# Four-layer graph network: where the biases of the projections are added

**Profiler page.** How to read it: one execution, slowest core, us unless ns; L and a number is a source line. 1 busy time by engine, 2 the same in 40 slices (tenths; PEclk the granted TensorE clock), 3 DMA queues, 4 the chain that set the end, 5 groups by cost and what they waited for, 6 DMA issues and landing times.

```text
span 2096.0 us, 37604 instructions
## 1 busy us (share of the span) xinstructions
PE 1704.5 (81%) x10730; PEld 1384.6 (66%) x10730; DVE 1543.6 (74%) x4844; ACT 1099.5 (52%) x2248; POOL 1443.3 (69%) x1482
## 2 busy tenths in 40 slices
PE   3878888788588988887399898998638899898986
PEld 2657666676467767676376676775427777777775
DVE  7865666766577877786488787887858877878875
ACT  3346645555677667765465555553453444445442
POOL 6777777777577777773777776770277777777771
PEclk9556565755599999999699999999855555555555
DMA  5232323323133333433434343341153444444430
GB/s 151 58 85 55 85 55 89 87 55 88 50 98 102 101 105 95 130 103 87 139 88 115 112 115 112 115 116 57 61 152 110 116 114 114 112 114 116 113 113 26
DMA packets 157259, 204.66 MB, mean 98 GB/s; under 512 B 46644, under 2 KB 122407, under 8 KB 156924
## 3 DMA queue, kind: packets, MB, share of 16 engines
q0 software_dynamic: 53376, 123.02, 21.7%
q1 hardware_dynamic: 102238, 77.10, 12.7%
q10 hardware_dynamic: 1442, 2.13, 0.3%
HBM read 169.32 MB, written 36.08 MB: 98 GB/s over the span
## 4 chain that ended last, share of the span: by engine, by line
PE 39%; ACT 8%; issue 5%; DVE 5%; SPq 1%; DMA 0%; DVEq 0%; ACTq 0%
PE p_w L1991 7%; PE p_d L902 5%; PE p_g L889 4%; PE p_d L831 4%; PE p_g L782 4%; PE p_w L1994 2%; PE p_qe L1955 2%; PE p_oh L1945 2%; PE p_o L816 1%; ACT oht L2073 1%; ACT L2098 1%; ACT ohn L2066 1%; PE p_o L819 1%; PE p_sm L1961 1%; PE p_sm L1966 1%
## 5 line engine op out<-in xcount | busy, mean ns | idle before, releaser
L713 POOL DMA_INDIRECT G<-h_d,idx x624 | 622.3, 997 | 250.7 <-issue 183.5
L1925 POOL DMA_INDIRECT G<-kv_d,idx x416 | 401.5, 965 | 161.6 <-issue 161.6
L713 POOL DMA_INDIRECT G<-in_x,idx x416 | 405.2, 974 | 138.4 <-issue 122.5
L782 PEld LDWEIGHTS p_g<-S,G 128*128 128x128 f32 x2080 | 349.0, 232 | 154.9 <-issue 113.9
L782 PE MATMUL p_g<-S,G 128*128 128x96 f32 (+1 forms) x2080 | 375.7, 312 | 75.4 <-issue 45.8
L1467 DVE TENSOR_TENSOR work<-work,p_d 128x312 f32 (+1 forms) x416 | 191.7, 463 | 128.0 <-PE p_d L794 56.4
L1349 DVE SCALAR_TENSOR_TENSOR S<-con,rel,shared 128x96 f32<-128x96 f32 (+1 forms) x1040 | 261.1, 292 | 0.2
L794 PE MATMUL p_d<-work 128*128 128x312 bf16 (+1 forms) x832 | 214.8, 353 | 39.3 <-DVE work L1467 28.3
L902 PE MATMUL p_d<-Sb,kv_s 128*128 128x288 f32 x728 | 222.9, 424 | 18.4 <-ACT kv_s L1120 18.4
L889 PE MATMUL p_g<-XH,hot 128*128 128x128 f32 x1400 | 181.3, 283 | 46.9 <-ACT hot L1113 46.9
L889 PEld LDWEIGHTS p_g<-XH,hot 128*128 128x128 f32 x1400 | 178.9, 199 | 57.3 <-issue 27.9
(11 more groups left out here) (312 smaller groups left out, 2939.8 us busy)
## 6 DMA issues: line engine op xcount, KB each, us to landing
work<-A_d SPq DMA_DIRECT2D x25, 800.0 KB, 5.4
A_d<-work SPq DMA_DIRECT2D x12, 1600.0 KB
G<-h_d,idx POOLq DMA_INDIRECT x624
G<-in_x,idx POOLq DMA_INDIRECT x416
kv_s<-low_d SPq DMA_DIRECT2D x52, 128.0 KB
G<-kv_d,idx POOLq DMA_INDIRECT x416
kv_s<-low_d SPq DMA_DIRECT2D x52, 96.0 KB
h_d<-XH SPq DMA_DIRECT2D x75, 64.0 KB
```

What stands on the lines that cost most here:

```text
L713: pool.indirect_dma_start(G[:, n % GRING, :], None, l.table, bass.IndirectOffsetOnAxis(ap=l.places[:, c:c + 1], axis=0)).then_inc(s_arr[i ...
L782: last = pe.matmul(p_g[:, g % PB, 0:width], G[:, c % GRING, :], S[:, c % (SRING * GR), 0:width], start=(k == 0), stop=(k == GR - 1))
L1925: pool.indirect_dma_start(G[:, c % KRING, :], None, d["kv"], bass.IndirectOffsetOnAxis(ap=idx[:, c:c + 1], axis=0)).then_inc(s_arr[c // QC ...
```

**Old kernel.**

- time, median of 3: 2100.36 us (2099.43 to 2105.55)
- profiled execution: 2097.91 us, span 2096.0 us
- mean granted TensorE clock: 0.741
- busy share of the span: PE 81%, PEld 66%, DVE 74%, ACT 52%, POOL 69%

**Computes.**

```python
def _L2_gnn_ref(x, edge_index, W, b):            # third layer
    agg = segment_sum(x[src], dst, num_segments=x.shape[0])
    return relu(agg @ W.T + b)

def _L3_gnn_ref(h, Wq, bq, Wk, bk, Wv, bv, row, col):   # fourth layer
    q = (h @ Wq + bq).reshape(n, 16, 8) * 16 ** -0.5
    k = (h @ Wk + bk).reshape(n, 16, 8)
    v = (h @ Wv + bv).reshape(n, 16, 8)
    ...                                          # softmax over each node's edges

x = _layernorm(x + _L2_gnn_ref(...))
x = _layernorm(x + _L3_gnn_ref(x, ...))
```

**Patch.** The three biases (linear, keys, values) are no longer added by VectorE. Each is split into three bf16 parts that add up to the float32 value; the parts lie in three partitions (`b_3`), and after each float32 product TensorE adds `ones_3` (3 by 128 ones) times the parts, a bf16 product of depth 3, into the same PSUM bank. VectorE's front is then one operation shorter. ScalarE copies keys and values from PSUM. VectorE does the front of pair u+1 before the back of pair u. The splitting (`bias_parts`) is done once by VectorE, near the end of the second pass of the sums (layer index 1). The queries' bias stays as it was.

```diff
--- before.py
+++ after.py
@@ -320,7 +320,6 @@
     w_bases = sb("w_bases", [P, 2, D])
     w_basis = sb("w_basis", [P, 2, 4, D])
     w_loop = sb("w_loop", [P, 2, D])
-    b_rows = sb("b_rows", [1, 6 * D])
     wrel = sb("wrel", [P, 2 * NCO])
     wsplit = sb("wsplit", [P, 3, 2 * NCO], BF16)
     wrest = sb("wrest", [P, 2, 2 * NCO])
@@ -349,6 +348,10 @@
     spread = sb("spread", [CB, CB, HEADS], BF16)
     w_lin = sb("w_lin", [P, D])
     w_qkv = sb("w_qkv", [P, 3 * D])
+    b_wide = sb("b_wide", [3, 6 * D])
+    b_rows = b_wide[0:1, :]
+    ones_3 = b_wide[:, 3 * D:3 * D + D // 2].bitcast(BF16)
+    b_3 = b_wide[:, 4 * D:6 * D].bitcast(BF16)
     b_all = sb("b_all", [P, 4 * D])
     y = sb("y", [P, 4, D])
     bn6 = sb("bn6", [P, 4, 6])
@@ -373,7 +376,6 @@
     w_3 = 3 * QG * D
     q_f = work[:, 0:w_3].rearrange("p (g t d) -> p g t d", g=3, d=D)
     q_p = work[:, w_3:w_3 + NT * QR * D // 2].bitcast(BF16).rearrange("p (t s d) -> p t s d", t=NT, d=D)
-    b_lin, b_kv = b_all[:, 0:D], b_all[:, 2 * D:4 * D]
     b_q = b_all[:, D:2 * D]
 
     typ = H[0:NSTEP].rearrange("p t d -> p (t d)")[:, 0:4 * 512].bitcast(I32).rearrange("p (f e) -> p f e", f=4)
@@ -477,6 +479,7 @@
     s_lowst = first_or_later[13:15]
     s_lowb, (s_sq, s_hots, s_get, s_got, s_Sb, s_bs2, s_blk) = first_or_later[0:2], first_or_later[2:9]
     s_A, (s_dm, s_da, s_tanh) = first_or_later[9:12], first_or_later[12:15]
+    s_bias = s_da
     counts_or_post = [sem(f"s_{k}_or_{m}") for k, m in (
         ("hot", "step"), ("bmm", "tab"), ("bad", "wide"), ("fold", "pen"), ("spill", "wipe"), ("zero", "row"),
         ("ast0", "pkv"), ("ast1", "kv"))]
@@ -950,11 +953,11 @@
 
         def last_product(u):
             if u >= 3:
-                pe.wait_ge(s_y0, u - 2)
+                pe.wait_ge(s_y, u - 2)
             for j in range(min(2, NT - 2 * u)):
                 t = 2 * u + j
-                last = pe.matmul(p_g[:, u % 3, j * D:(j + 1) * D], aggT[:, t * P:(t + 1) * P], w_lin[:], start=True,
-                                 stop=True)
+                pe.matmul(p_g[:, u % 3, j * D:(j + 1) * D], aggT[:, t * P:(t + 1) * P], w_lin[:], start=True, stop=False)
+                last = pe.matmul(p_g[:, u % 3, j * D:(j + 1) * D], ones_3, b_3[:, 0:D], start=False, stop=True)
             last.then_inc(s_o, 1)
 
         def last_transposed(u):
@@ -978,8 +981,10 @@
             if u >= 3:
                 pe.wait_ge(s_kv, u - 2)
             for j in range(min(2, NT - 2 * u)):
-                last = pe.matmul(p_d[:, u % 3, j * 2 * D:(j + 1) * 2 * D], H[:, 2 * u + j, :], w_qkv[:, D:3 * D],
-                                 start=True, stop=True)
+                pe.matmul(p_d[:, u % 3, j * 2 * D:(j + 1) * 2 * D], H[:, 2 * u + j, :], w_qkv[:, D:3 * D], start=True,
+                          stop=False)
+                last = pe.matmul(p_d[:, u % 3, j * 2 * D:(j + 1) * 2 * D], ones_3, b_3[:, 2 * D:4 * D], start=False,
+                                 stop=True)
             last.then_inc(s_pkv, 1)
 
         def queries(g):
@@ -1068,6 +1073,14 @@
             act.wait_ge(s_xtr, u + 1)
             act.activation(H[:, 2 * u:2 * u + n, :].rearrange("p t d -> p (t d)"), p_xt[:, 0:n * D],
                            ACT.Copy).then_inc(s_xtc, 1)
+
+        def keys_values(u):
+            n = min(2, NT - 2 * u)
+            act.wait_ge(s_pkv, u + 1)
+            if u >= 3:
+                act.wait_ge(s_kvst[u % 3], 16 * (u // 3))
+            act.activation(kv_s[:, u % 3, 0:n, :], p_d[:, u % 3, 0:n * 2 * D].rearrange("p (t d) -> p t d", t=n),
+                           ACT.Copy).then_inc(s_kv, 1)
 
         def wipe(k):
             for ap in wiped:
@@ -1192,10 +1205,15 @@
                         lows_copy(PAY_AT[i - 6])
 
         def post_body():
-            for u in range(DUOS):
-                deviations(u)
-                last_copy(u)
-                wipe(u)
+            for u in range(DUOS + 2):
+                if u < DUOS:
+                    deviations(u)
+                if 0 <= u - 1 < DUOS:
+                    last_copy(u - 1)
+                if 0 <= u - 2:
+                    keys_values(u - 2)
+                if u < DUOS:
+                    wipe(u)
                 if 0 <= u - 3 < TPARTS:
                     chunk_tables(u - 3)
             for i in range(QGROUPS + 2):
@@ -1632,6 +1650,8 @@
                     for j in items(l, i):
                         if 0 <= j < NG:
                             one_hots(l, j)
+                if l.n == 1 and i == l.ng + 5:
+                    bias_parts()
                 if l.kind != "tanh":
                     if (t := tile_at(l, i - 6)) is not None:
                         inverse(t)
@@ -1652,6 +1672,27 @@
                     dve.tensor_scalar(rel[:], rel[:], -float(W), None, ALU.add).then_inc(s_it, 1)
                     dve.tensor_scalar(base_w[:], base_w[:], float(W), float(BMAX), ALU.add,
                                       ALU.min).then_inc(s_it, 1)
+
+        def bias_parts():
+            b, r = b_all[0:3, :], q_r[0:3].rearrange("p t k d -> p (t k d)")
+            high, mid = (q_s[0:3].rearrange("p q s d -> p (q s d)")[:, k * 4 * D:(k + 1) * 4 * D] for k in range(2))
+            dve.wait_ge(s_bq, 1)
+            dve.wait_ge(s_qzd, 16)
+            dve.memset(ones_3, 1.0)
+            dve.tensor_copy(high, b).then_inc(s_bias, 1)
+            dve.wait_ge(s_bias, 1)
+            dve.tensor_tensor(r, b, high, ALU.subtract).then_inc(s_bias, 1)
+            dve.wait_ge(s_bias, 2)
+            dve.tensor_copy(mid, r).then_inc(s_bias, 1)
+            dve.wait_ge(s_bias, 3)
+            dve.tensor_tensor(r, r, mid, ALU.subtract).then_inc(s_bias, 1)
+            dve.wait_ge(s_bias, 4)
+            dve.tensor_scalar(b_3, r, con[0:3, C_ID + 2:C_ID + 3], None, ALU.mult).then_inc(s_bias, 1)
+            for k, part in ((1, mid), (0, high)):
+                dve.wait_ge(s_bias, 6 - k)
+                dve.scalar_tensor_tensor(b_3, part, con[0:3, C_ID + k:C_ID + k + 1], b_3, ALU.mult,
+                                         ALU.add).then_inc(s_bias, 1)
+            dve.wait_ge(s_bias, 7)
 
         def row_tables(n):
             if n == 0:
@@ -1682,10 +1723,8 @@
             dve.wait_ge(s_o, u + 1)
             if u >= 2:
                 dve.wait_ge(s_done, u - 1)
-            dve.tensor_tensor(y[:, two, :], p_g[:, u % 3, 0:n * D].rearrange("p (t d) -> p t d", d=D), bc(b_lin, 1, n),
-                              ALU.add).then_inc(s_y0, 1)
-            dve.wait_ge(s_y0, u + 1)
-            dve.scalar_tensor_tensor(y[:, two, :], y[:, two, :], 0.0, XA[:, tiles, :], ALU.max, ALU.add).then_inc(s_y, 1)
+            dve.scalar_tensor_tensor(y[:, two, :], p_g[:, u % 3, 0:n * D].rearrange("p (t d) -> p t d", d=D), 0.0,
+                                     XA[:, tiles, :], ALU.max, ALU.add).then_inc(s_y, 1)
             dve.wait_ge(s_y, u + 1)
             for j in range(n):
                 last = dve.bn_stats(bn6[:, two.start + j, :], y[:, two.start + j, :])
@@ -1707,14 +1746,6 @@
                                          y[:, k, :], mv[:, k, 0:1], rstd[:, k, :], ALU.subtract, ALU.mult)
             last.then_inc(s_done, 1)
 
-        def keys_values(u):
-            n = min(2, NT - 2 * u)
-            dve.wait_ge(s_pkv, u + 1)
-            if u >= 3:
-                dve.wait_ge(s_kvst[u % 3], 16 * (u // 3))
-            dve.tensor_tensor(kv_s[:, u % 3, 0:n, :], p_d[:, u % 3, 0:n * 2 * D].rearrange("p (t d) -> p t d", t=n),
-                              bc(b_kv, 1, n), ALU.add).then_inc(s_kv, 1)
-
         def scaled(g):
             n = min(QG, NT - g * QG)
             dve.wait_ge(s_pq, g + 1)
@@ -1731,13 +1762,11 @@
 
         def post_body():
             aside = dve.value_load(np_i[0:1, 2:3], min_val=0, max_val=NT)
-            for u in range(DUOS + 2):
-                if u < DUOS:
-                    last_front(u)
-                if 0 <= u - 2:
-                    keys_values(u - 2)
-                if u < DUOS:
-                    last_back(u, aside)
+            last_front(0)
+            for u in range(DUOS):
+                if u + 1 < DUOS:
+                    last_front(u + 1)
+                last_back(u, aside)
                 if 1 <= u < 8:
                     row_tables(u - 1)
             dve.wait_ge(s_bq, 1)
```

**Outcome.** The edit cost 1.3% of the run time.

The changed kernel took 2126.81 us (median of 8 runs, 2123.48 to 2131.15), the kernel before 2099.89 us beside it: a ratio of 1.0128, with a 95% interval of 1.0111 to 1.0146. That is 27 us slower, where 2097 us with a range of 2089 to 2103 had been forecast. The profiled execution took 2126.49 us, its span 2124.3 us.

The account below looks back on a forecast made before the run. VectorE set the stage's pace; without its two adds TensorE would become the limit. Ten pairs save 4 us, minus 1 for the first three, minus 0.5 for splitting, about 3 us: 2097 us, range 2089 to 2103.

Parts of the forecast that it names:

- Where TensorE would be the limit: Stage after the third layer's sums: without VectorE's two adds TensorE becomes the limit, at 2.8 us per pair with its gaps.
- The price of the bias products: Four short bf16 products per pair on TensorE, estimated at 0.5 to 0.7 us more per pair.
- The clock: First three pairs run at granted clock 0.57: added products cost twice, TensorE already the limit, nothing saved, perhaps 1 us lost.
- The saving of 4 us: Ten pairs of the changed stage save about 0.4 us each, from 3.23 us per pair, once TensorE is the limit.
- 4 minus 1 minus 0.5: Sum in us: ten pairs' saving, less the first three pairs' possible loss, less the splitting; given as about 3 us.
- The splitting of the biases: Eight small VectorE operations ending the second layer, some 4 us in an idle 6.93 us, counted as 0 to 1 us.
- The counter-case: Bias products cost TensorE 1.2 us per pair, not 0.6; kernel 2107 us; slower by over 0.3% had chance 0.08.

**Why the prediction was wrong.**

**The main cause.** The bias products have 3 rows between products of 128 rows. Their weight loads began only together with their own matmul instead of under the product ahead, and so did the next large load. At the low clock each bias product thereby cost about 0.3 us more than the same product of 128 rows, four times per pair, and TensorE's clock, which in the kernel before was 1.00 (2.4 GHz) from 1490 to 1515 us, was granted 0.50 (1.2 GHz) from 1475 us to the last pairs. A pair of tiles took 5.88 us instead of 3.23 us. With the same products padded to 128 rows by zeros, and nothing else changed, the kernel took 2100.38 us against 2126.81 us; padded to 64 rows it took 2126.55 us.

**Where TensorE would be the limit: right in kind.** The prediction said that with VectorE's two additions gone TensorE would set the pace, at 2.8 us per pair. TensorE did set it, but at 5.88 us. The 2.8 us were reached (2.87 us) only with bias products of 128 rows and the linear product made one pair earlier, which gave 2091.55 us.

**The price of the bias products: the step that failed first.** It was put at 0.5 to 0.7 us per pair, from one short bf16 product of 387 columns and 327 ns, and doubled at the low clock. That product's duration says what the product takes, not what it does to its neighbours. In the changed kernel the linear product of a tile took 0.94 us with its bias, from its start to the next, and keys and values 1.48 us:

```profile
1474.02 0.80 PE L959 MATMUL p_g<-w_lin,work 128*128 128x128 f32 x2
1474.75 0.28 PE L960 MATMUL p_g<-b_wide 3*128 3x128 bf16 x1
1474.96 0.80 PE L959 MATMUL p_g<-w_lin,work 128*128 128x128 f32 x2
```

Before, at the same clock, they took 0.43 us (two tiles in 1477.57 - 1476.71 = 0.86 us) and 0.85 us:

```profile
1476.71 1.06 PE L956 MATMUL p_g<-w_lin,work 128*128 128x128 f32 x4
1477.57 1.91 PE L981 MATMUL p_d<-w_qkv,XH 128*128 128x256 f32 x4
```

That is 2 x 0.51 + 2 x 0.63 = 2.3 us per pair, against 1.0 to 1.4 us that the prediction allows at the low clock. Of it 4 x 0.3 = 1.2 us are the stops, the time lost to the late weight loads, by the comparison with 128 rows at the same clock.

**The clock: the step that failed with it.** The prediction gave the low clock to the first three pairs alone and took it as given that it would rise as before. In the stage it never did. As an estimate from the figures above, a pair at the low clock without the stops would have taken 5.88 - 1.2 = 4.7 us, where it took 3.63 us at the full clock with products of 128 rows: of the 2.65 us that a pair lost, about 1.2 us are the stops, about 1.1 us the clock, and 0.4 us the ring described below. The prediction also held that TensorE was the limit already in those first pairs; before, from 1480 to 1485 us, VectorE was busy for 4.70 of 5 us and TensorE for 2.49.

What the runs show of the cause of the low clock is an association: without bias products, with them at 128 rows, and with two shallow ones per pair the clock rose to 1.00; with four shallow ones, of 3, 64 or 1 rows, it stayed at 0.50. (From the fourth pair on every kernel, that of before too, has one more shallow product per pair, the table product of 16 rows.) That columns of depth 3 as such hold it down is excluded, since two products per pair with as many of them let it rise (0.50 until 1487 us, 1.00 from 1490 us), although it fell back from 1520 to 1525 us. Once it had risen, a pair took 3.57 us there, no more than the 3.63 us with 128 rows. This does not price the stops at the full clock: one of the two bias products came right behind the shallow table product and was not held up, and TensorE waited for ScalarE ahead of the other.

The Trainium skill, "TensorE: Matmul & The Clock Gate", Part 1, says that the throttled state is the default and that activity releases it; the windows agree in so far as the clock rose only in the kernels whose products followed each other with fewer stops, though the profile calls TensorE busy for 51.00 of 51 us where it did not rise. Why the stops go with the low clock, and what four stops would cost at the full clock, stays open. Stops are not its only company either: in the attention sweep of the kernel before, from 1570 to 2070 us, TensorE was busy for 447 of 500 us and its clock was 0.50, and no run here varied that.

**The saving of 4 us: wrong even without the bias products.** The prediction had the pair fall from 3.23 to 2.8 us by throughput. With the bias products left out a pair took 3.47 us and the kernel 2100.18 us. The front now runs ahead of the back of the pair before it, but TensorE still made the next linear product only behind the transposes of the pair whose back had just ended. VectorE's front and back, the transposes, the product and the next front became one ring, in which VectorE waited 1.2 us per pair for the product; before, it had been ready a turn earlier, and VectorE's fronts waited for it only ahead of the first pair. Making the linear product one pair earlier, with bias products of 128 rows, took the pair from 3.63 to 2.87 us and the kernel to 2091.55 us. The terms of the prediction, 4 minus 1 minus 0.5, also add up to 2.5 us and not to the 3 us that it wrote; that is small beside the rest.

**The splitting of the biases: right as far as the traces show.** It was put at 0 to 1 us in an idle stretch of 6.93 us. It filled 4.4 us of it, and VectorE's next operation began at 996.81 us against 996.36 us. The start of the stage cannot show so little: it was 1472.15 us against 1471.95 us, but over all eight traces it lies between 1467.29 and 1478.03 us.

**The counter-case.** The prediction named costlier bias products, because of their weight loads and their change of type, as the way to 2107 us: 1.2 us per pair. That they were costlier was so; 2.3 us per pair were measured, the weight loads were the reason and the change of type was not, and the loss was 27 us and not 7, since the low clock was left out of it.

**What to carry to other kernels.**

A small product placed between large ones on TensorE has to be priced by the distance from one large product to the next with it in between, and by whether its weight load (PEld) begins ahead of its matmul; padding it with zero rows to the depth of its neighbours gave back 26 us here and cost no time that showed. When an operation is moved one turn ahead on one engine, look for what feeds it on the next engine: if that still stands behind the old turn, the saving turns into a wait. And a stage whose clock has just risen late in the profile before is not sure of it after a change; price it at both clocks.

**What the runs showed of the hardware.**

Weight loads of 1, 3, 16 and 64 rows behind products of 128 rows were not drawn ahead of them: all began with their own matmul, and so did loads of 128 rows behind such products. A load of 128 rows behind 128 began 0.22 us early, bf16 behind float32, and a float32 load of 1 row behind float32 was held back, so the type does not decide it. Two shallow ones can overlap: in the kernel with one bias product for a pair of tiles, where the bias product of 3 rows followed the table product of 16 rows, its load began 0.17 us early. So different row counts alone do not hold a load back; what sets 3 rows behind 16 apart from 3 rows behind 128 was not tested.

```profile
1503.23 0.33 PE L979 MATMUL p_o<-agg,spread 16*128 16x387 bf16 x1
1503.24 0.09 PEld L958 LDWEIGHTS p_g<-b_wide 3*128 3x128 bf16 x1
1503.41 0.27 PE L958 MATMUL p_g<-b_wide 3*128 3x256 bf16 x1
```

The Trainium skill, in "TensorE: Matmul & The Clock Gate", Part 2, says that TensorE draws a weight load ahead of matmuls in flight when the row groups do not conflict or when it goes to the background weight buffer. The loads of 128 rows agree; that a load of 1, 3 or 64 rows is held back behind a product of 128 is the limit of it that was measured here. The same section says that the time of a load does not depend on its rows, and the traces agree between 3 rows (98 ns) and 64 rows (100 ns), both at the clock 0.50; a load of 128 rows that ran under a product took 0.10 us at 1.00 and 0.15 us at 0.50.
